# Moving the third pair's y product, its weight loads, the bias rows, and the last turn of the gated z in a one-core attention, convolution and low-rank mixture kernel

### What does this kernel compute?

```
x: (32, 64, 1024), B=32 batches of S=64 rows; cond: (32, 128)
att   = softmax(MLP(cond))                                  # 8 kernels mixed per batch
y     = einsum('boi,bih->boh', sum_k att*W_k, x) + att @ bias_k
Q,K,V = y * sign-like vectors, 4 heads of 256;  causal over the batch's 64 rows
x     = x + (sigmoid(4 * scale * Q K^T) masked) V
c     = grouped conv1d(x, 9 taps, groups of 16 channels) + cond @ cw^T + fside
z     = c @ A^T (512);  q = c @ Wq^T (16);  r = q @ keys^T (64 experts)
gate  = softmax over the top 16 of r, else 0
out   = x + 2 * ((z * gate) @ B^T)
```

### Which lines change?

1. The y product of the third pair (number 2) is issued right behind that of the second pair, one step earlier. VectorE writes its yT and GpSimd its kT one step earlier as well. Its x is loaded by ScalarE's queue into the space of `wk0` (`x_third`), once that is read; the third pair's other uses of x read it there.
2. The third pair's two weight blocks are copied on chip from `agg_sb[0]` on SyncE's queue, ahead of the store of the table; the store of the table's four chunks is split into two ahead of the first regroup and two behind it.
3. The store of the bias rows to HBM and the first loads of them go from ScalarE's queue to SyncE's, ahead of the weight copies. SyncE waits for the store to land before it issues anything behind it.
4. GpSimd binds all of the second pair's kT (ScalarE did two of its eight tiles). GpSimd makes one of the four `a_lo` pieces and VectorE three (two and two before). GpSimd starts the third pair's `x_lo` at `c_step` 5 and not at the first gate.
5. The first pair's router products stand between products of `z_first(0)` and no longer between those of the third y. Three of the second pair's regroup DMAs are issued by ScalarE.
6. In the last step the transposes of `zg` stand in the middle of the low pass of pair 14's output product, and the first half of the last output goes to the bank `ps_c[1]`, where the wait for VectorE's read of `ps_z[0]` is left out.

```diff
                    r_sb[:].rearrange("p h d -> p (h d)")[:, 0:S * NK].rearrange("p (s k) -> p s k", k=NK)]
+        x_third = wk0[:].rearrange("p f s k -> p (f s k)").rearrange("p (h d) -> p h d", h=H)
         agg_sb = [c_sb[:].rearrange("p q m -> p (q m)"), o_sb[:].rearrange("p j c -> p (j c)")]
...
         def is_second(pair):
...
+        def is_third(pair):
+            return pair is not None and isinstance(pair[0], int) and number(pair) == 2
+
+        def x_of(pair):
+            return x_third if is_third(pair) else x_sb[pair[1]]
...
         def is_last(pair):
...
+            def bias_first(n, k):
+
+                sp.dma_start(bias_bc[n % 2][:, :, k, :],
+                             bias_d[2 * n:2 * n + 2, k * S:(k + 1) * S].rearrange("(a b) s -> a b s", a=1)
+                             .to_broadcast([P, 2, S])).then_inc((bias_in, cbias_in)[k][n % 2], 16)
...
             def regroup(pair):
...
                 for j in range(1 if is_first(pair) else 2):
-                    for g in range(G):
+                    for g in range(1 if is_second(pair) and j else G):
                         lo = j * S + g * GC
...
-            def agg_store(form, dram):
-                for c in range(CH):
+            def agg_store(form, dram, chunks):
+                for c in chunks:
                     sp.dma_start(dram[:, c * CW:(c + 1) * CW],
...
                          ).then_inc(vb_in, 16)
+            sp.wait_ge(bias_sb_rdy, 1)
+            sp.dma_start(bias_d, bias_sb[:].rearrange("b k s -> b (k s)")).then_inc(bias_out, 16)
+            sp.wait_ge(bias_out, 16)
+            bias_first(1, 0)
+            bias_first(0, 1)
+            sp.wait_ge(bm_rdy, 2)
+            bias_first(2, 0)
             sp.wait_ge(zeros, 1)
...
             agg_pair(0, wt_sb, wt_in)
-            agg_store(0, agg_t)
+            for j in range(2):
+                sp.dma_start(wt_sb[0][j * S:(j + 1) * S, j * S:(j + 1) * S],
+                             agg_sb[0][4 + j:P:B, :]).then_inc(wt_in[0], 16)
+            agg_store(0, agg_t, range(2))
             def step(a, c, f):
...
                     regroup(c)
+                    agg_store(0, agg_t, range(2, CH))
                     sp.wait_ge(agg_rdy[1], 2)
                     agg_pair(1, wn_sb, wn_in)
-                    sp.wait_ge(scratch_out[0], CH * 16)
-                    load_weights(nxt, 0)
-                    load_pair(nxt)
-                    load_bias(nxt, 0)
-                    agg_store(1, agg_n)
+                    bias_first(1, 1)
+                    agg_store(1, agg_n, range(CH))
                 elif nxt is not None:
                     load_bias(nxt, 0)
+                if is_second(c):
+                    sp.wait_ge(scratch_out[0], CH * 16)
                 if c is not None and not is_first(c):
...
                         wait(pool, y_rdy, n * 2 + 1 + j)
-                        bind(4 * j, 2 if is_second(pair) and j else 4).then_inc(k_rdy, 1)
+                        bind(4 * j, 4).then_inc(k_rdy, 1)
             def a_low(i):
...
                 wait(pool, ax_mm, n * 2 - 2)
-                nc.gpsimd.tensor_tensor(x_lo[par][:], x_sb[par][:], x_hi[par][:].bitcast(F32),
+                nc.gpsimd.tensor_tensor(x_lo[par][:], x_of(pair)[:], x_hi[par][:].bitcast(F32),
                                         ALU.subtract).then_inc(xlo_rdy, 1)
             def conv_low(pair):
...
             def step(a, c, f):
-                if a is not None:
+                if a is not None and not is_third(a):
                     bind_k(a)
...
                     a_low(0)
-                    a_low(1)
+                    bind_k((1, 0))
                 if is_first(f):
-                    pool.wait_ge(gate_rdy, 1)
+                    pool.wait_ge(c_step, 5)
                 if a is not None and not is_first(a) and not is_second(a):
...
                 wait(act, xlo_rdy, n - 1)
-                nc.scalar.activation(x_hi[par][:], x_sb[par][:], ACT.Copy).then_inc(xhi_rdy, 1)
-
-            def bind_k_last_head(pair):
-
-                n = number(pair)
-                act.wait_ge(y_rdy, n * 2 + 2)
+                nc.scalar.activation(x_hi[par][:], x_of(pair)[:], ACT.Copy).then_inc(xhi_rdy, 1)
+
+            def bind_k_last_head():
+
+                act.wait_ge(y_rdy, 2)
                 act.wait_ge(bind_dve, 8)
-                wait(act, s_mm, n)
                 for i in (6, 7):
...
                                      ACT.Copy).then_inc(bias_sb_rdy, 1)
-                act.wait_ge(bias_sb_rdy, 1)
-                act.dma_start(bias_d, bias_sb[:].rearrange("b k s -> b (k s)")).then_inc(bias_out, 16)
-
-            def bias_load(b, k):
-
-                act.dma_start(bias_bc[b][:, :, k, :],
-                              bias_d[2 * b:2 * b + 2, k * S:(k + 1) * S].rearrange("(a b) s -> a b s", a=1)
-                              .to_broadcast([P, 2, S])).then_inc((bias_in, cbias_in)[k][b], 16)
+
+            def x_third_load():
+
+                act.wait_ge(wk_step, 2)
+                act.wait_ge(x_in[0], 16)
+                act.dma_start(x_third.rearrange("p h d -> p (h d)"), x[2 * P:3 * P, :]).then_inc(x_in[0], 16)
+
+            def regroup_rest(pair):
+
+                act.wait_ge(x1_rdy, 4)
+                act.wait_ge(c_mm, 2)
+                for g in range(1, G):
+                    lo = S + g * GC
+                    act.dma_start(xg[:, 1, g, 0:M + 1],
+                                  x1_sb[pair[1]][lo:lo + GC, :, 0:M + 1]).then_inc(xg_in[G + g], 16)
             def query_out(pair):
...
                 if is_first(a):
-                    bind_k_last_head(a)
+                    bind_k_last_head()
                     bias_rows()
...
                     regroup_second(c)
-                    bind_k_last_head(a)
                 if f is not None:
                     query_out(f)
+                if is_first(f):
+                    regroup_rest(c)
+                if f is not None:
                     router_exp(f)
...
                 if is_first(a):
+                    x_third_load()
                     agg_out(0, 0)
...
                     act.dma_start(wt_sb[1][0:S, 0:S], agg_sb[0][2:P:B, :]).then_inc(wt_in[1], 16)
-                    act.wait_ge(bias_out, 16)
-                    bias_load(1, 0)
-                    bias_load(0, 1)
-                    bias_load(1, 1)
                     agg_out(1, 0)
...
                     dve.wait_ge(wt_in[1], 32)
+                    dve.wait_ge(wt_in[0], 32)
                     dve.wait_ge(scratch_out[0], CH * 16)
...
                         x1_sb[par][:, ph, j:j + M].rearrange("p q (h m) -> p q h m", h=H),
-                        by_phase(r_sb), by_phase(x_sb[par]), ALU.add).then_inc(x1_rdy, 1)
+                        by_phase(r_sb), by_phase(x_of(pair)), ALU.add).then_inc(x1_rdy, 1)
             def final(pair, j):
                 n, par = number(pair), pair[1]
+                bank = ps_c[1] if is_last(pair) else ps_z[j]
                 wait(dve, o_mm, n * 2 + 1 + j)
...
                 nc.vector.tensor_tensor(o_sb[:, j, :].rearrange("p (q m) -> p q m", q=4),
-                                        ps_z[j][:].rearrange("p (q m) -> p q m", q=4),
+                                        bank[:].rearrange("p (q m) -> p q m", q=4),
                                         x1_sb[par][:, 4 * j:4 * j + 4, j:j + M], ALU.add).then_inc(o_rdy, 1)
             def step(a, c, f):
...
                 if is_first(f):
-                    a_low(2)
-                    a_low(3)
+                    for i in range(1, PIECES):
+                        a_low(i)
                 if a is not None and not is_first(a) and not is_second(a):
...
                     bias_mask(a, 1)
-                if a is not None:
+                if a is not None and not is_third(a):
                     y_out(a)
...
                     masked(a)
+                if is_second(a):
+                    y_out((1, 0))
                 if c is not None:
...
-            def y_product(pair, routed=None):
+            def y_product(pair):
...
                     else:
-                        wait(pe, r_rdy, n * 4 - 2 + 2 * j)
+                        wait(pe, r_rdy, (2 if is_third(pair) else n * 4 - 2) + 2 * j)
                     for k in range(4):
...
                         last = nc.tensor.matmul(out_k,
-                                                x_sb[par][:, h, half * P:(half + 1) * P],
+                                                x_of(pair)[:, h, half * P:(half + 1) * P],
                                                 wt_sb[par][:], start=True, stop=True)
...
                     last.then_inc(y_mm, 1)
-                    if routed is not None and j == 0:
-                        query_turn(routed)
-                    if routed is not None and j == 1:
-                        route_product(routed)
             def scores(pair):
...
                         wait(pe, k_rdy, n * 2 + 1 + h // 2)
```

(34 more changed lines are left out.)

### What did one profiled run look like?

One profiled execution on the slowest core, in us unless ns is written; L12 is line 12 of the kernel. 1 busy time (PEld: TensorE's weight loads), 2 busy tenths in 40 slices (PEclk: granted clock), 3 DMA queues, 4 the chain that ended last, 5 costly groups with the idle time before them and its releaser, 6 DMA issues.

```text
span 353.9 us, 8069 instructions
## 1 busy us (share of the span) xinstructions
PE 345.1 (98%) x2811; PEld 320.4 (91%) x2811; DVE 229.7 (65%) x634; ACT 85.1 (24%) x171; POOL 113.0 (32%) x85
## 2 busy tenths in 40 slices
PE   7979999999999999999999999999999999999996
PEld 6769889999899999989899998989999898999885
DVE  5877897856566584756658475665847565674542
ACT  5325270302213040221304022130402213030110
POOL 4335406133242403324240332424132242411100
PEclk9999999999999999999999999999999999999999
DMA  6956654425152432515252251424224142503202
GB/s 228 366 151 199 146 186 103 95 72 110 59 102 72 111 86 80 117 37 102 69 116 81 81 115 52 88 72 113 82 87 107 65 81 85 95 1 86 35 30 91
DMA packets 41343, 35.87 MB, mean 101 GB/s; under 512 B 16424, under 2 KB 33392, under 8 KB 41328
## 3 DMA queue, kind: packets, MB, share of 16 engines
q1 hardware_dynamic: 38524, 30.40, 33.6%
q10 hardware_dynamic: 2804, 5.28, 4.5%
HBM read 17.68 MB, written 9.46 MB: 77 GB/s over the span
## 4 chain that ended last, share of the span: by engine, by line
PE 93%; DVE 4%; DMA 1%; issue 1%; ACT 1%; POOL 0%; ACTq 0%; DVEq 0%; POOLq 0%
PE ps_c L1240 16%; PE ps_y L1177 8%; PE ps_z L1304 8%; PE ps_z L1305 8%; PE ps_z L1313 7%; PE ps_z L1360 7%; PE ps_z L1359 7%; PE ps_z L1364 7%; PE ps_y L1223 6%; PE ps_s L1199 4%; PE ps_z L1266 2%; PE ps_s L1210 2%; PE ps_t L1321 2%; DMA xg<-x_sb 1%; PE ps_t L1256 1%
## 5 line engine op out<-in xcount | busy, mean ns | idle before, releaser
L534 POOL TENSOR_TENSOR c_lo<-c_sb,c_hi 128x1024 fp32r<-128x1024 f32 x15 | 36.0, 2401 | 130.3 <-ACT c_hi L705 120.6
L1240 PE MATMUL ps_c<-toep_sb,xg 128*128 128x128 f32 x512 | 63.9, 278 | 0.3 <-DMA xg<-x_sb 0.3
L1240 PEld LDWEIGHTS ps_c<-toep_sb,xg 128*128 128x128 f32 x512 | 59.7, 191 | 1.4 <-DMA xg<-x_sb 0.4
L1304 PE MATMUL ps_z<-a_hi,c_hi 128*128 128x264 f32 x224 | 60.0, 300 | 0.0
L503 POOL TENSOR_TENSOR kT<-yT,qk 128x512 f32<-128x512 f32 (+1 forms) x32 | 31.8, 1015 | 84.0 <-DVE yT L854 84.0
L1305 PE MATMUL ps_z<-a_lo,c_hi 128*128 128x264 f32 x224 | 56.6, 283 | 0.0
L1033 DVE TENSOR_TENSOR o_sb<-ps_z,x_sb 128x512 f32<-128x512 f32 x31 | 21.4, 692 | 51.1 <-PE ps_z L1364 48.7
L1359 PE MATMUL ps_z<-b_hi,zt_hi 128*128 128x512 f32 x112 | 43.7, 390 | 0.0
L1360 PE MATMUL ps_z<-b_lo,zt_hi 128*128 128x512 f32 x112 | 43.7, 390 | 0.0
L1305 PEld LDWEIGHTS ps_z<-a_lo,c_hi 128*128 128x128 f32 x224 | 42.3, 189 | 0.0
L1304 PEld LDWEIGHTS ps_z<-a_hi,c_hi 128*128 128x128 f32 x224 | 42.2, 188 | 0.0
(11 more groups left out here) (186 smaller groups left out, 565.7 us busy)
## 6 DMA issues: line engine op xcount, KB each, us to landing
x_sb<-in_x SPq DMA_DIRECT2D x16, 512.0 KB, 3.5
xg<-x_sb SPq DMA_DIRECT2D x124, 64.5 KB, 2.5
out<-o_sb SPq DMA_DIRECT2D x31, 256.0 KB, 2.0
a_raw<-in_a_t ACTq DMA_DIRECT2D x4, 528.0 KB, 5.8
b_raw<-in_b_t ACTq DMA_DIRECT2D x4, 512.0 KB, 6.5
bias_bc<-bias_d SPq DMA_DIRECT2D x28, 64.0 KB, 3.2
wk<-in_pair_w SPq DMA_DIRECT2D x2, 256.0 KB, 4.2
toep_sb<-in_toep ACTq DMA_DIRECT2D x1, 512.0 KB, 4.1
```

The costliest lines, as they stand in the source:

```text
L534: nc.gpsimd.tensor_tensor(c_lo[:], c_sb[:], c_hi[:].bitcast(F32), ALU.subtract).then_inc(clo_rdy, 1)
L1240: last = nc.tensor.matmul(ps_c[j][:, g * P:(g + 1) * P], xg[:, j, g, k:k + M], toep_sb[:, g, k, :], start=(k == 0), stop=(k == 1))
L1304: nc.tensor.matmul(bank, c_hi[:, q, :], a_hi[:, q, cols], start=(q == 0), stop=False)
```

### How long did it take before?

| what | value |
|---|---|
| measured time, median of 3 (lowest to highest) | 357.08 us (357.05 to 357.4) |
| profiled execution: its own time | 355.63 us |
| profiled execution: span of the core | 353.9 us |
| PE (TensorE matmul) busy | 345.1 us, 98% of the span |
| DVE (VectorE) busy | 229.7 us, 65% |
| POOL (GpSimd) busy | 113.0 us, 32% |
| ACT (ScalarE) busy | 85.1 us, 24% |
| PE busy in 0 to 10, 10 to 20, 20 to 30 us | 7.40, 9.76, 7.77 us |
| PE busy in 30 to 320 us | 289.94 us of 290 |
| PE busy in 340 to 354 us | 10.44 us of 14 |
| granted TensorE clock, every stretch | 1.00 of full speed |

### What happened to the run time?

About level: a run takes 0.41% more time than it did.

| what | before | after |
|---|---|---|
| median (lowest to highest), 16 runs each, timed together | 356.98 us (355.54 to 357.51) | 357.83 us (357.06 to 359.33) |
| ratio to the kernel before, 95% interval | | 1.0041 (1.0027 to 1.0056) |
| span of the profiled execution | 353.9 us | 356.3 us |
| first convolution starts | 26.59 us | 30.13 us |
| scores of the third pair start | 41.47 us | 43.22 us |

What follows compares the result with a forecast made beforehand. TensorE was taken to bound the kernel; -0.3 us at the start and -0.45 us at the end made about -0.7, rounded to -0.6 us for small stalls: 356.5 us, 8 times in 10 between 355.2 and 358.2 us.

Steps and rivals of the forecast that it cites:

- -0.3 us at the start: Start of the kernel: about 1.8 us from the filled hole, nearly all eaten by a first convolution about 1.5 us later.
- -0.45 us at the end: Last step: the 0.35 us wait for VectorE's read goes, the turn's hand-over is hidden; last output about 0.45 us earlier.
- only TensorE's holes at the start and the end can give time: Whole kernel: TensorE is busy 98% of the span and hardly idles between 30 and 320 us.
- the third y would fill the hole ahead of the second pair's scores: Start: the third y, two halves of 0.89 us, falls into TensorE's 1.94 us wait for kT, giving about 1.8 us.
- the change pays for it on SyncE's queue: Start: behind bias store and loads, second pair's weights go out about 2 us later, its y product some 1.5 us later.
- VectorE's third a_lo piece may cost a small stall: Small stalls behind VectorE's third a_lo piece, for which the sum of about -0.7 us was rounded to -0.6 us.
- the last two chunks of the table would hold VectorE up at the first convolution's output: First convolution: later store chunks can hold VectorE up, moving the start's sum another half microsecond in either direction.
- The prediction's way to a slower kernel, 358.3 us: Queue delay exceeds the hole and held-up VectorE stalls TensorE at two places; slower by over 0.2% given 0.26.

### Why the prediction missed

The main cause: SyncE issues the bias store and then waits for it to land before it issues anything else, and the copy of the second pair's weights, for which TensorE waits, stands behind that wait. SyncE stood from 14.64 to 19.75 us; the copy went out at 21.47 and not at 18.56 us; TensorE idled 2.46 us ahead of the second y product, whose clock was then halved. With the bias rows put back on ScalarE's queue the changed kernel took 354.79 us in the median and not 357.83, a ratio of 0.9943 to the kernel before (0.9919 to 0.9967) instead of 1.0041 (1.0027 to 1.0056). With the weight copies moved ahead of that wait, on the same queue, it took 355.35 us. And that part alone, in the kernel before, made it slower by 0.40% (0.17 to 0.64%).

The prediction was 356.5 us, faster by 0.6 us with the kernel before at 357.08. Its sum had two terms, -0.3 us at the start and -0.45 us at the end. From the traces the 2.4 us between the two profiled spans are +1.94 us up to the fourth pair's scores, +0.39 us of the loop's pace, which is not the change's, +0.05 us up to pair 14's output product, and nothing (12.65 against 12.67 us) from there to the end.

- That only TensorE's holes at the start and the end can give time was right: between 60 and 310 us TensorE is busy all the time in both traces.
- That the third y would fill the hole ahead of the second pair's scores was right. With the bias rows back on ScalarE it stands there at 23.38 us, 0.22 us of waiting for kT is left of 1.94, and the third pair's scores start at 40.27 and not 41.47 us.
- That the change pays for it on SyncE's queue was right in its mechanism and too small in its size, and this is the step that failed. The weights' copy was put about 2 us later and the second y product 1.5 us later. They came 2.91 us (21.47 against 18.56) and 2.47 us (23.68 against 21.21) later. The slip is in the sum: the prediction's own terms, the store landed at 19.0 us and then 2.32 us of bias loads, give 21.3 us for the copy, 2.8 us later and not 2. Each of the two terms was off, but they cancel: the store landed at 19.75 us, and the loads took 1.60 us.
- The clock was left out: the sum has no term for it, though it has TensorE idle for longer ahead of the second y product. The y product behind the hole took 3.65 us at a granted clock of 0.50, where 1.95 us is its time at 1.00: 1.7 us. With products that keep TensorE busy during the hole it took 2.02 us, and the median was 357.06 us and not 357.83. The Trainium skill, "TensorE: Matmul & The Clock Gate", Part 1, says that the engine's clock gate passes half or all of the pulses, by how busy the engine has been; the trace agrees, with 0.50 and 1.00 as the two levels (0.87 and 0.92 are windows that hold some of both).
- So the bias store, its wait and the loads on SyncE's queue, which the prediction priced at 1.5 us, cost 3.04 us of the median (357.83 against 354.79): 2.27 us with the clock held at full (357.06 against 354.79) and 0.77 us more by the clock.
- Together the first convolution came 3.54 us later and not 1.5. From the y product to the convolution it took 4.82 us at full clock (29.27 - 24.45, with the hole filled) and 6.45 us in the changed kernel, so the clock is about 1.6 us of this and the queue about 1.9. Behind the convolution the third y, no longer needed between the z products, gives about 1.8 us back, so that the third pair's scores are 1.75 us later and not 0.3 us earlier.
- That VectorE's third a_lo piece may cost a small stall fits: TensorE waits 0.23 us for `attnT` ahead of the third pair's m product, and VectorE works from the a_lo pieces to it without a gap. That the last two chunks of the table would hold VectorE up at the first convolution's output was not borne out: in the changed kernel VectorE's conv output runs directly behind its own work, with no wait listed. The prediction's way to a slower kernel, 358.3 us, asked for both this and a queue delay larger than the hole; only the delay came, and 358.3 us follows from no terms that it gives.
- The tail was to give 0.45 us and gave nothing: from the first matmul of pair 14's output product to the first of the last output it took 3.88 us, before 3.68 us, and to the end of the span the same. The wait for VectorE's read of `ps_z[0]` did go. But ScalarE's copy writes `zt_hi`, which pair 14's product still reads, and so waits for the end of that product; the transposes within it only put that end 0.44 us later. With the copy written to a tile that is free the distance fell to 3.18 us (one execution). The prediction followed one of the copy's two waits, the one on the transposes, and not the one on the product.

The store's landing is not one number either. It took 4.6 to 5.9 us in the five traces with the third pair's x load of 512 KB in flight (5.1 us both in the changed kernel and with the bias rows on ScalarE's queue), and 4.2 us in the three without it. That load, issued at 15.07 us and landing 5.3 us later, is the likely cause, though it was not varied by itself.

The kernel before is itself not one number: in one comparison 14 of its 23 runs took 355.0 to 355.8 us, at a mean granted clock of 0.998 to 1.000, and 9 took 356.8 to 357.8 us, at 0.994 or 0.995. With products of ones in its own hole of 1.94 us the upper group was gone in 12 runs (355.1 to 356.3 us). The prediction took its rows from an execution of 355.63 us at a clock of 1.00, and its starting time, 357.08 us, from three executions that by their times (357.05 to 357.4 us) are of the upper group. A hole filled is thus worth more against the median than the rows show, and with the bias rows on ScalarE's queue the change gives about 0.9 us against the kernel before at full clock.

### What carries over to other kernels?

A wait on an engine that issues DMAs is a wait for everything behind it (here one of 5.1 us): place a store, its landing and its reload behind every copy that a busy engine needs, or on an engine with nothing urgent to issue. The Trainium skill, "DMA: Bandwidth & Descriptors", "Issuing engines are not separate DMA queues", says that transfers of all issuing engines share the same 16 DMA engines and that another issuer only saves issue time; these runs agree as far as the transfer goes (5.1 us for the store on either queue), and add that what an issuer waits for is what makes the choice worth 3 us here. Before the rows of a trace are set against a median, see whether the profiled execution and the median have the same granted clock: here 355.63 us at 1.00 stood beside 357.08 us. When work is moved so that its result is ready earlier, list all waits of the consumer, the guard on the tile it overwrites too: here the second one ended last.

### What was not expected of the hardware?

TensorE's clock fell to 0.50 behind a hole of 2.46 us in the changed kernel (and behind one of 2.44 us in the run whose last turned z goes to another tile), but stayed at 1.00 behind a hole of 2.39 us when the kernel before had its bias rows moved to SyncE and nothing else changed. The same kernel does both: of the changed kernel's 16 executions three kept a mean clock of 1.000, eleven ran at 0.994 or 0.995 and two at 0.990. It shows in the times: with the old hole of 1.94 us 355.0 to 356.3 us at 0.998 to 1.000 and 356.8 to 357.9 us at 0.993 to 0.995, and 354.35 to 354.93 us (5 runs, 0.999 or 1.000) with the hole filled by useful work. The lost clock is worth 1.75 us between the medians of the two groups of the kernel before, and 0.5 us in the changed kernel, where other waits stand behind it.
